# Each pair of expert-row gathers waits for its own sum, and both are issued ahead of the norm's power

## What was changed

The buffer `where` (the row numbers of one batch, both choices) becomes two, one for each choice. Before a pair of gathers GpSimd waits for the earlier pair of the same choice, copies that choice's row numbers, and waits for the sum that reads this choice's rows: `sum1` for the first, `sum2` for the second. Both pairs are issued ahead of the variance and power (`rh`) of the turn; before, the second pair was issued behind them.

```diff
-        where = sb("where", [P, TOPK * QT], U32)
+        where = [sb(f"where{k}", [P, QT], U32) for k in range(TOPK)]
...
-        GP = Steps(sem("g_pool"), "where")
+        GP = Steps(sem("g_pool"), "where0 where1")
...
-                if k == 0:
-                    if t.ref - lag >= 1:
-                        for n in range(TOPK):
-                            pool.wait_ge(s_yg[n], t.b(lag) * (16 * QT))
-                            pool.sem_inc(s_seen[pool.engine], 1)
-                    pool.tensor_copy(where[:].unsqueeze(1), keep["place_y"][:, bass.ds(t.b(lag), 1), :]).then_inc(GP.sem, 1)
-                    passed(pool, GP, "where", t, lag)
-                    passed(pool, SD, "sum2", t, lag, 1)
+                if t.ref - lag >= 1:
+                    pool.wait_ge(s_yg[k], t.b(lag) * (16 * QT))
+                    pool.sem_inc(s_seen[pool.engine], 1)
+                pool.tensor_copy(where[k][:].unsqueeze(1), keep["place_y"][:, bass.ds(t.b(lag), 1), k * QT:(k + 1) * QT]).then_inc(GP.sem, 1)
+                passed(pool, GP, f"where{k}", t, lag)
+                passed(pool, SD, "sum1" if k == 0 else "sum2", t, lag, 1)
                 for tt in range(QT):
-                    n = k * QT + tt
-                    pool.indirect_dma_start(yg[:, k, tt, :], None, keep["ys"][:, :], bass.IndirectOffsetOnAxis(where[:, n:n + 1], 0))\
+                    pool.indirect_dma_start(yg[:, k, tt, :], None, keep["ys"][:, :], bass.IndirectOffsetOnAxis(where[k][:, tt:tt + 1], 0))\
                         .then_inc(s_yg[k], 16)
...
                 if t.on(-1):
                     gather(t, -1, 0)
+                    gather(t, -1, 1)
                 if t.on(0):
                     passed(pool, SD, "aggr", t, 0)
...
                     pool.tensor_tensor(rh[:, 1, :], rh[:, 0, :], halfneg[:], ALU.pow).then_inc(HP.sem, 1)
-                if t.on(-1):
-                    gather(t, -1, 1)
```

## The program it belongs to

```python
x = x + _L0_xattn_ref(ctx_2048, _layernorm(x, axis=-1), L0_xattn_b, itok)
x = x + _L0_ffn_ref(_layernorm(x, axis=-1), ...)      # attention, then experts: top 2 of 8
x = x + _L1_xattn_ref(_layernorm(x, axis=-1), ctx_2048, ...)   # rmsnorm, @ W_in, plus the scan of the context
x = x + _L1_ffn_ref(_layernorm(x, axis=-1), ...)      # fp8 rounding, @ kernel, + bias
```

## Baseline

| | before |
|---|---|
| time, median of 3 runs | 1580.97 us (1580.28 to 1586.5) |
| the profiled execution's own time | 1584.15 us |
| its span in the profile | 1582.5 us |
| busy: TensorE, VectorE, ScalarE, GpSimd | 86%, 68%, 46%, 33% |
| first gather of the last phase starts | 1385.43 us |
| last gather of the last phase starts | 1550.8 us |
| length of one indirect gather on GpSimd, median | 1.056 us |

### Its profile

How to read it: one execution, slowest core, us unless ns; L and a number is a source line. 1 busy time by engine, 2 the same in 40 slices (tenths; PEclk the granted TensorE clock), 3 DMA queues, 4 the chain that set the end, 5 groups by cost and what they waited for, 6 DMA issues and landing times. The chain is left out here.

```text
span 1582.5 us, 40679 instructions
## 1 busy us (share of the span) xinstructions
PE 1367.5 (86%) x12368; PEld 915.0 (58%) x12385; DVE 1075.3 (68%) x2885; ACT 720.1 (46%) x1429; POOL 520.4 (33%) x652
## 2 busy tenths in 40 slices
PE   1789999999999999999999369999999999957775
PEld 1245554555545455454544257788888888835554
DVE  3677787777877778777744266665664545548886
ACT  1455665656656556555542044434434434312332
POOL 4312324323233333433221134444430000056662
PEclk9999999899989999899986579999999999968887
DMA  2522222022221222124000043333321111033341
GB/s 81 180 81 81 94 81 82 25 93 93 77 71 37 93 87 78 35 78 139 22 6 17 29 139 101 97 104 100 97 86 46 46 46 43 32 100 110 100 118 57
DMA packets 99309, 121.98 MB, mean 77 GB/s; under 512 B 9635, under 2 KB 86835, under 8 KB 99254
## 3 DMA queue, kind: packets, MB, share of 16 engines
q1 hardware_dynamic: 78470, 79.56, 15.9%
q0 software_dynamic: 10176, 31.47, 6.8%
q10 hardware_dynamic: 10608, 10.23, 1.9%
HBM read 56.70 MB, written 64.52 MB: 77 GB/s over the span
## 5 line engine op out<-in xcount | busy, mean ns | idle before, releaser
L455 ACT ACTIVATE prob<-s 128x512 f32<-128x512 f32 (+1 forms) x512 | 273.0, 545 | 230.5 <-PE s L906 120.2
L1404 DVE CAST hid_h<-hf 128x256 bf16<-128x256 f32 x312 | 109.8, 353 | 156.2 <-ACT hf L1340 154.0
L598 DVE TENSOR_REDUCE negm_x<-s 128x2 f32<-128x512 f32 x256 | 170.7, 682 | 61.5 <-PE s L876 58.8
L598 DVE TENSOR_REDUCE negm_c<-s 128x2 f32<-128x256 f32 (+1 forms) x256 | 138.2, 549 | 66.8 <-PE s L878 64.3
L1461 PE MATMUL hb<-nx_h,w_h 128*128 128x256 bf16 x624 | 171.2, 274 | 11.2 <-ACT hf L1340 6.7
L1340 ACT ACTIVATE hf<-hb,b 128x256 f32<-128x256 f32 x312 | 135.4, 474 | 96.9 <-PE hb L1461 77.7
L1476 PE MATMUL yb<-w_h,hid_h 128*128 x624 | 170.0, 272 | 8.4 <-DVE hid_l L1407 7.7
L1461 PE MATMUL hb<-nx_l,w_h 128*128 128x256 bf16 x624 | 171.0, 274 | 0.0
L1461 PE MATMUL hb<-nx_h,w_l 128*128 128x256 bf16 x624 | 170.9, 274 | 0.0
L1476 PE MATMUL yb<-w_h,hid_l 128*128 x624 | 170.0, 272 | 0.0
L1476 PE MATMUL yb<-w_l,hid_h 128*128 x624 | 170.0, 272 | 0.0
(11 more groups left out here) (287 smaller groups left out, 2928.5 us busy)
## 6 DMA issues: line engine op xcount, KB each, us to landing
xs<-empty SPq DMA_DIRECT2D x143, 256.0 KB, 4.0
wf<-in_fc POOLq DMA_DIRECT2D x28, 512.0 KB, 4.3
xt<-xs SPq DMA_DIRECT2D x39, 256.0 KB, 2.7
ys<-yt ACTq DMA_DIRECT2D x39, 256.0 KB, 2.2
ctxb<-in_ctx SPq DMA_DIRECT2D x16, 512.0 KB, 4.2
res<-in_x SPq DMA_DIRECT2D x16, 256.0 KB, 2.8
u_d<-uo SPq DMA_DIRECT2D x16, 256.0 KB, 2.3
u<-u_d SPq DMA_DIRECT2D x16, 256.0 KB, 2.8
```

Source lines behind the costliest of these rows:

```text
L455: act.activation(prob[:, n % NPT, :, lo:S], s2[n % 2][:, :, lo:S], ACT.Exp).then_inc(p_full, 1)
L598: v.tensor_reduce(negm[k][:, qq, h0:h0 + 3:2], s1[n % 2][:, :, 0:keys], AX.X, ALU.max, negate=True).then_inc(s1_free, 1)
L1404: v.tensor_copy(hid[0][:, f, :], hf[:, f % NH, :]).then_inc(s_hi, 1)
```

## A guess before measuring

GpSimd's in-order work was to bound each last-stage turn: 3.77 + 2 x (0.9 + 2.51) + 1.44 = 12.0 us, say 12.2, against 10.9. Over 13 turns 17 us more, about 1 back: 1581 + 16 = 1597 us, range 1587 to 1606.

## Measured

Slower: a run takes 1.1% more time than it did.

The changed kernel takes 1601.02 us (median of 7 runs, 1593.27 to 1602.92) against 1582.04 us before on the same chip. The ratio is 1.0111 with a 95% interval of 1.0087 to 1.0134: slower by 1.1%. The profiled execution took 1601.71 us, its span is 1599.9 us.

The account below looks back on a forecast made before the run.

Parts of the forecast that it names:

- What the landing was to give back: Last stage: gather landings leave the turn, so VectorE's waits for gathers, 26.0 us in all, mostly go.
- The ring's sum: Last-stage turn from xh to xh through GpSimd's in-order work: 12.0 us, say 12.2, against 10.9 before.
- an allowance: Semaphores and contention in a last-stage turn, raising its forecast from 12.0 to 12.2 us.
- copy and wake-up: On GpSimd before each pair of gathers: a copy of 0.48 us and the delay behind it, together estimated at 0.9 us.
- The number of turns: Last stage: 13 turns, from where the other norm begins to the last that gathers, 1.3 us longer each: 17 us more.
- the 1 us: Ends of the last stage: about 1 us comes back, where landings are no longer waited for.

## Looking back

### Why the prediction was right, with one term too small

The forecast was 1597 us, slower by 1%; measured were 1601.02 us, ratio 1.0111.

- **Main cause.** The forecast held that GpSimd, which runs in order, would become the limit, and it did. With both pairs ahead of it, the norm's power that VectorE's first step of the next turn (`xh`) needs comes late: that step waited for GpSimd 23.3 us over eight turns of the loop, and a turn grew from 10.80 to 12.85 us. With the power left out (a product on VectorE in its place) and the early gathers kept, the turn fell to 10.40 us and the kernel to 1571.64 us, under the 1580.36 us of the kernel before in that series. With the second pair put back behind the power, and the rest of the change kept, the time was that of before (ratio 1.0003, interval 0.9985 to 1.0021).
- **What the landing was to give back** came as forecast. VectorE's waits for gathered rows fell from 26.0 to 9.1 us. But those waits were about 0.8 us of a loop turn (7.1 us over nine turns), and the new wait is about 2.9 us.
- **The ring's sum**, with the term that was too small. The ring runs from one `xh` to the next: VectorE's statistics, then on GpSimd the other norm's power, twice a copy of row numbers and a pair of gathers, and at last variance and power. It was forecast at 12.0 us, 12.2 with an allowance. Measured in one turn: from `xh` to the first copy 3.60 us (forecast 3.77), the pairs 2.68 and 2.62 us (2.51 each), variance, power and start of `xh` 1.54 us (1.44), copy and wake-up (the time from the copy's end to its gather's start) 1.17 and 1.23 us. The last is the term that was mis-sized: an estimate of 0.9 us each, 0.6 us too little in a turn. In it the copy was put too high (0.48 us; measured 0.19 and 0.27), and so the wake-up far too low (0.42 us was left for it; measured 0.99 and 0.97). In most turns of the kernel before, the second sum ended later than the copy and hid this time. The first turn of its loop did not hide it, and showed 1.24 us:

```profile
1435.81 0.25 POOL L1573 COPY where<-place_y 128x4 uint32 x1
1437.05 1.07 POOL L1578 DMA_INDIRECT yg<-ys,where  x1 [0.99 <-POOL where L1573]
```

With one copy for both pairs, and the rest of the change kept, the turn fell by 1.20 us to 11.65 us and the kernel took 1589.0 us: that is the second of the two terms. With every turn of the phase written out instead of a loop, copy and wake-up took 0.48 and 0.46 us, the turn 10.32 us and the kernel 1569.62 us.

- **The number of turns** hid part of this miss. The forecast gave 13 turns 1.3 us each, 17 us; with the measured 12.85 us in place of 12.2 the same reckoning would have given 25 us, and 1605 us. In the trace the two written-out ones among these turns took 10.7 and 10.5 us after the change and 10.6 and 12.6 before, together 2.0 us less; the loop's eleven, 12.83 us each on the mean against 10.72, lost 23.2 us. Over the 13 turns, from `xh` to `xh`, that is 162.3 us against 141.1, so 21.2 us. Ahead of and behind those turns 1.8 us came back, where 1 us was forecast; and in the profiled executions the phases in front, which nothing had changed, ended 2.0 us earlier after the change. Of all this only the 1 us was foreseen, so it was in part luck that the forecast came within about 4 us of the result.
- **How the loss divides.** With the order alone changed, and one buffer, the turn was 11.65 us, 0.85 more than before, and the kernel took 1591.29 us (ratio 1.0058); splitting the buffer on top of it made the turn 12.85, 1.20 more. In the old order the same split cost 0.3 us a turn and nothing in the kernel's time. The split is dear only where the copies stand in the ring. The forecast had the first pair start earlier, as it waits only for the first sum; that bought nothing in this order: with one buffer and both pairs early the turn was 11.65 us, whether the first pair waited for the first sum or for the second.
- **TensorE.** Its granted clock between 1437 and 1535 us fell from 0.84 to 0.76 of full speed, a mean between its two levels of 1.2 and 2.4 GHz, with TensorE busy for 66.2 us of these 98 against 74.3. It does not set the turn: VectorE waited for TensorE's product 1.2 us in eight turns, and for GpSimd 23.3 us.

The Trainium skill, "DMA: Bandwidth & Descriptors", section "SWDGE vs HWDGE vs iDMA", has the descriptors of a DMA issued from GpSimd computed by software there, not by dedicated hardware. The traces fit this, though they show only that the engine is taken: a gather of 128 rows occupies GpSimd for 0.97 us (median after), and whatever stands behind it in that engine's program waits.

The Trainium skill, "DMA: Bandwidth & Descriptors", section "Rules for kernel authors", tells one to issue a DMA early and to wait for it late. Here the early issue did remove the waits for landings (26.0 to 9.1 us), and the kernel still lost 1.1%.

### What to carry to other kernels

Before moving a DMA issue forward on an engine that runs in order, add up what the issue itself occupies there and look at which small step now stands behind it, and who waits for that step. A landing is latency that another order can hide; the issue, its copy of the indices and the wake-up between them are work on that engine. Here two copies with their wake-ups and two pairs, all ahead of the power, took 7.7 us of a turn. A wake-up that is hidden behind a longer wait shows its length only where that wait is short or gone, so look for a turn in which it is not hidden; here the kernel before had one.

### What the runs showed of the hardware that was not expected

- In the changed kernel the idle time on GpSimd between a copy and the gather that uses it, where no other wait stood there, was 0.27 to 0.29 us in written-out turns and 0.96 to 0.99 us in the loop, and between variance and power 0.08 us (from 1481.63 to 1481.71) and 0.36 us. The loop's waits compare with a value computed in a register, and another semaphore step follows each of them; written out, the waits compare with constants. Which of the two takes the time was not separated.
- The first gather of a pair took 1.30 to 1.41 us in one turn of the changed kernel's loop (from 1508.56 us) and 1.06 to 1.09 us in one turn with every turn written out (from 1476.24 us); the second took about 0.95 us in both. The loop is not the reason by itself: in the loop of the kernel before, the first gather took 1.07 us in one pair and 1.50 us in the other (at 1501.33 and 1505.48 us). What lengthens it was not separated.
